# A state-space mixer on one core: the second half's state products move behind half a projection, and their carry behind the convolution

**Profiler page.** How to read it: one execution, slowest core, us unless ns; L and a number is a source line. 1 busy time by engine, 2 the same in 40 slices (tenths; PEclk the granted TensorE clock), 3 DMA queues, 4 the chain that set the end, 5 groups by cost and what they waited for, 6 DMA issues and landing times.

```text
span 1736.0 us, 32360 instructions
## 1 busy us (share of the span) xinstructions
PE 1682.9 (97%) x9984; PEld 1386.1 (80%) x9984; DVE 1402.1 (81%) x2307; ACT 1175.1 (68%) x2444; POOL 876.3 (50%) x653
## 2 busy tenths in 40 slices
PE   6889999999999999999999999999999999999988
PEld 5678878888788887888788887888878887888867
DVE  7779985899849997599966999499984999759984
ACT  3268872788638884488836887378854888358870
POOL 2136660467505664166623666056641667226663
PEclk9999999999999999999999999999999999999999
DMA  3333220322112221222113222122212221123213
GB/s 110 119 132 103 80 71 13 132 92 93 46 73 92 80 81 39 98 89 91 50 37 127 81 92 64 50 96 93 80 45 92 80 92 63 38 103 99 80 56 121
DMA packets 79249, 141.87 MB, mean 82 GB/s; under 512 B 18512, under 2 KB 20560, under 8 KB 77904
## 3 DMA queue, kind: packets, MB, share of 16 engines
q1 hardware_dynamic: 79056, 139.52, 24.5%
HBM read 133.20 MB, written 6.30 MB: 80 GB/s over the span
## 4 chain that ended last, share of the span: by engine, by line
PE 76%; issue 8%; POOL 8%; DVE 2%; ACT 1%; POOLq 0%; DVEq 0%; ACTq 0%
PE ps L777 36%; PE ps L807 20%; PE ps L859 6%; PE ps L846 5%; PE ps L870 5%; PE ps L833 2%; POOL wl L668 2%; POOL xdl L674 2%; POOL gT L689 1%; POOL sqa L698 1%; POOL lm L682 1%; DVE acc L1097 1%; PE ps L786 1%; PE ps L817 1%; PE ps L823 0%
## 5 line engine op out<-in xcount | busy, mean ns | idle before, releaser
L777 PE MATMUL ps<-xnT_hi,wh 128*128 128x512 f32 x1152 | 477.8, 415 | 19.4 <-issue 13.3
L777 PE MATMUL ps<-xnT_hi,wl 128*128 128x512 f32 x1152 | 454.1, 394 | 0.0
L777 PE MATMUL ps<-xnT_lo,wh 128*128 128x512 f32 x1152 | 452.9, 393 | 0.0
L958 ACT ACTIVATE lm<-cb,sTg 128x128 f32<-128x128 f32 x1024 | 324.9, 389 | 114.9 <-PE ps L807 114.9
L689 POOL TENSOR_TENSOR gT<-y,zb 128x512 f32<-128x512 f32 x128 | 243.8, 1905 | 208.7 <-DVE y L1178 208.7
L1097 DVE SCALAR_TENSOR_TENSOR acc<-ps,cpar,acc 128x1023 f32<-128x1023 f32 (+2 forms) x216 | 276.8, 1281 | 48.1 <-ACT acc L938 42.4
L674 POOL TENSOR_TENSOR xdl<-xdt,sTg 128x512 f32<-128x512 f32 x128 | 137.5, 1074 | 282.5 <-DVE xdt L1136 282.1
L777 PEld LDWEIGHTS ps<-xnT_hi,wh 128*128 128x128 f32 x1152 | 218.2, 189 | 69.2 <-issue 30.9
L668 POOL TENSOR_TENSOR wl<-wraw,wh 128x512 fp32r<-128x512 f32 x144 | 187.1, 1300 | 156.8 <-ACT wh L931 156.8
L777 PEld LDWEIGHTS ps<-xnT_hi,wl 128*128 128x128 f32 x1152 | 217.7, 189 | 49.9
L777 PEld LDWEIGHTS ps<-xnT_lo,wh 128*128 128x128 f32 x1152 | 218.8, 190 | 39.3
(11 more groups left out here) (209 smaller groups left out, 3039.2 us busy)
## 6 DMA issues: line engine op xcount, KB each, us to landing
cb<-cum_rows SPq DMA_DIRECT2D x128, 512.0 KB, 3.8
wraw<-wt_in SPq DMA_DIRECT2D x147, 256.0 KB, 2.6
ow<-owt_in SPq DMA_DIRECT2D x8, 2048.0 KB, 7.5
xin<-x_in SPq DMA_DIRECT2D x8, 256.0 KB, 4.7
ffn_factor<-ff SPq DMA_DIRECT2D x8, 256.0 KB, 4.5
xc<-ffn_factor SPq DMA_DIRECT2D x8, 256.0 KB, 2.7
xc<-x_in SPq DMA_DIRECT2D x8, 256.0 KB, 2.9
out<-th SPq DMA_DIRECT2D x8, 256.0 KB, 2.0
```

Source lines behind the costliest of these rows:

```text
L777: mm = pe.matmul(bank(proj_bank(n, h)), wt[:, n % 3, k * P:(k + 1) * P], xt[:, k, sl(h)], start=i == 0, stop=i == 3 * KT - 1)
L958: i = act.activation(lm[:, 2 * h + a, chunk(c)], cb[:, a, chunk(cc)], ACT.Relu, bias=sT[:, 0, cc, 2 * p + a:2 * p + a + 1], scale=-1.0)
```

**Old kernel.**

- time, median of 3: 1742.43 us (1742.03 to 1744.09)
- profiled execution, its own time: 1737.71 us
- its span: 1736.0 us
- PE busy: 1682.9 us (97%)
- PE weight loads busy: 1386.1 us (80%)
- VectorE busy: 1402.1 us (81%)
- ScalarE busy: 1175.1 us (68%)
- GpSimd busy: 876.3 us (50%)
- mean granted TensorE clock: 0.993

**Task.**

```
xn   = layernorm(x)                                   # 1024 tokens x 512
proj = xn @ in_proj_w.T                               # gate z, x, B, C, dt; 128 heads of 64, 8 groups
xBC  = silu(conv4(xBC) + conv_b)                      # causal, 4 taps, per channel
cum  = cumsum(softplus(dt + dt_bias) * A)             # in chunks of tokens
scores  = (C B^T) * exp(cum_i - cum_j) * mask * dt    # per chunk and head
y_intra = scores @ x
states  = (dt * exp(cum_last - cum) * x)^T @ B        # one state per chunk and head
prev    = scan over chunks: exp(cum_last) * prev + state
y_inter = (C * exp(cum)) @ prev
g   = groupnorm((y_intra + y_inter + D*x) * silu(z)) * norm_w
s   = g @ out_w.T
out = x + s * silu(ffn(xn))                           # ffn: low-rank experts, top 2 of 8
```

**Change tried.** The state products of the second half are issued one half of the z projection later on TensorE, behind `intra(p, 0)`; VectorE's carry of them is issued behind the convolution of the next step. In the last step of a group there is no z projection and no convolution, and there only the order of the state products and the intra products changes.

```diff
                     turn_x(g, p, 1)
                     states(g, p, 0)
                     project(g, 4 + 2 * p, 1)
-                    states(g, p, 1)
                     intra(g, p, 0)
                     if more:
                         project(g, 5 + 2 * p, 0)
+                    states(g, p, 1)
                     inter(g, p, 0)
                     if more:
                         project(g, 5 + 2 * p, 1)
...
                     carry(g, p, 0)
                     decayed_scores(g, p, 0, 1)
                     decayed_scores(g, p, 1, 0)
-                    carry(g, p, 1)
                     if more:
                         convolve(g, 3 + p)
+                    carry(g, p, 1)
                     combine(g, p, 0)
                     if more:
                         silu(g, 3 + p)
```

**Forecast.** TensorE was taken to set the pace, VectorE nearly as full, with no work added or removed. Stalls of 3 x 1.1 us x 8 groups, about 26 us more, gave 1764 us, range 1745 to 1777.

**Effect.** Run time went up by 1.0%.

The changed kernel takes 1759.68 us (median of 4, 1756.36 to 1761.19) against 1742.23 us of the kernel before on the same chip: ratio 1.0105, 95% interval 1.009 to 1.012. That is 17.5 us slower. Its profiled execution spans 1756.8 us, at a granted clock of 0.992.

The account below looks back on a forecast made before the run.

Parts of the forecast that it names:

- The time and the sign: Whole kernel: 1764 us, range 1745 to 1777; chances faster 0.09, within 0.2% 0.12, slower 0.79.
- VectorE's hole: VectorE ahead of the convolution: idle about 1.4 us waiting for ScalarE's take, everything after it about 1.05 us later.
- The step that failed: First L1164 multiply on VectorE: half of 2.01 us, ended at about 968.4 already, for TensorE's slot at 968.38.
- slack used up: TensorE's first intra product: comes at 968.38 instead of 969.25, so the slack is gone and VectorE's delay reaches TensorE.
- The place: TensorE's first intra product in the next step: ready at about 987.2 against a slot at 986.1, stall about 1.1 us.
- The sum: TensorE stalls over the eight groups: about three of 1.1 us in each, about 26 us, some perhaps absorbed at group ends.
- every second step is long: Steps within a group: the stall moves ScalarE's next take but one, so it builds up every second step.
- the step that TensorE can do: Loop over eight pairs of heads: TensorE's rows follow without idle time, a step repeating every 17.76 us.

**Why the prediction was right in its number and wrong in part of its chain.**

**Main cause.** The change makes TensorE wait for VectorE in two places, and removes no work. First, the first half's intra products, `intra(p, 0)`, now follow the projection at once and meet a decayed-scores multiply of VectorE that isn't done. Second, with the carry behind the convolution VectorE idles until ScalarE has taken the projection into `acc` (the hole), and everything behind comes late, above all the combination that frees bank 6 for the next intra products. With both taken out (on VectorE the multiply ahead of the first half's carry, on ScalarE the takes 1.2 us earlier) the same order ran in 1731.85 us, 9.7 us under the kernel before; with the multiply's wait alone left it was 17.8 us over it, with the hole alone left 6.3 us over it, and with both, which is the change, 17.5 us over it. The two do not add up; in the steps behind a hole the wait for the multiply goes away. There GpSimd's product `xdl` starts 0.11 us behind the multiply (994.15 against 994.04 us), the multiply takes 0.72 us, and it is done at 994.76 us, ahead of the intra products at 994.91 us. With the hole closed `xdl` is ahead again (994.31 against 994.49 us), and TensorE waits 0.46 us.

**The time and the sign were right.** 1764 us was forecast, in a range of 1745 to 1777 us; 1759.68 us was measured. That it came so close is in part luck, as the sum below shows.

**VectorE's hole was right.** The forecast was that VectorE would idle 1.4 us ahead of the convolution, since ScalarE's take ends 1.4 us after the place where the carry stood. After the change the rows show 0.60 to 1.46 us. Putting the takes earlier closed it to 0.16 us, so it is the take that ends it. Moving the carry alone, with TensorE's old order, cost 27.8 us.

**The step that failed** is the sentence that the multiply "half of 2.01 us, ended at about 968.4 already", just in time for the slot at 968.38 us that the intra products took over from the state products. The 2.01 us are two multiplies of unequal length. In the kernel before, the first has 1.41 us and the second 0.68 us:

```profile
967.40 1.41 DVE L1164 TENSOR_TENSOR lm<-lm,sc 128x512 f32<-128x512 f32 x1
```

```profile
968.73 0.68 DVE L1164 TENSOR_TENSOR lm<-lm,sc 128x512 f32<-128x512 f32 x1
```

So it ended at about 968.8 us (967.40 + 1.41), some 0.4 us behind the slot, with no hole at all. It is the first that is long because GpSimd's `xdl` was under way when it began (the last section). The prediction took this for slack used up and put the whole stall on the hole. But in the first step of a group of the changed kernel, where there is no hole yet, TensorE already waits (0.57 us at 941.01 us), and with the hole closed it waits 0.46 us in every step but the first and the kernel still takes 1761.0 us. What looked like a side effect of the hole is a cost of its own, enough for the whole loss.

**The place was wrong too.** The hole's delay was to reach TensorE at `intra(p, 0)` of the next step. In the changed kernel it arrives earlier, at the second half's intra products, `intra(p, 1)`, of the same step, which need bank 6 (0.36 us at 985.26 us), and right behind them at the next step's turned x, which needs the silu:

```profile
987.47 0.42 PEld L833 LDWEIGHTS ps<-ident,xc 128*128 128x128 f32 x4 [0.20 <-DVE xc L1115]
```

A delay enters at the first instruction that needs the late engine, and here the first one is bank 6's next writer.

**The sum had the wrong terms.** Three stalls of 1.1 us in a group were forecast, 26 us in all. Against before, seven steps of one group (each from its first turned x to the next step's) differ by +0.65, +0.46, +0.38, -0.20, +0.44, -0.18 and +0.43 us: 2.0 us a group, 16 us in all. In the later part every second step is long, as forecast. The steps in between are shorter than before, which the forecast had not: it took 17.76 us for the step that TensorE can do, but with both waits taken out the new order has 17.50 us. A reading of the rows for that, not isolated by a run: in the old place the second half's state products start right behind the end of GpSimd's `xdl` (968.38 us, against 967.20 + 1.06 = 968.26 us) and take 0.87 us, in the new one 0.67 us. The seven steps sum to 123.95 us before and to 122.49 us with both waits out: 1.46 us a group, some 12 us in all, which the new order could give and the two waits eat up. Against those 122.49 us the changed kernel's 125.93 us hold 3.4 us of waits a group, 27.5 us in all. So the forecast's 26 us is near the waits, but by luck: they are five long steps of about 0.65 us, two of them for the multiply, and not three of 1.1 us; and the gain, which the forecast put at nothing, brought the loss down to 17.5 us.

**What stays open.** The multiply ahead of the first carry was not put into the kernel before by itself. Its trace has no wait of TensorE for the multiply, so nothing is expected of it, but that was not measured. Nor was the gain of the new order measured apart from the two edits that take the waits out; ScalarE's edit alone brought the kernel before nothing (1743.34 us beside 1743.19 us).

**What to carry to other kernels.**

Before an engine's instruction is moved earlier, read the end of each thing that it needs singly, and not half of a merged row: 0.4 us of it made one of the two waits here. Before an instruction is moved away from a place, ask what it was filling there: this carry hid 1.4 us of another engine's time, and the engine behind it in the chain paid. When two waits mask each other, taking one out can show nothing (the hole alone: no gain) or a part (the multiply's wait alone: 11.2 us faster), and only a run with both out (27.2 us faster) tells what an order is worth.

**What the runs showed of the hardware.**

**Two elementwise multiplies hold each other up.** The multiply on VectorE (both inputs in SBUF) has 0.68 us when GpSimd is idle, as the second one at 968.73 us above. In the kernel before, GpSimd's `xdl` product starts 0.2 us ahead of the first, keeps its usual 1.05 us, and VectorE's has 1.41 us (967.40 to 968.81 us):

```profile
967.20 1.06 POOL L674 TENSOR_TENSOR xdl<-xdt,sTg 128x512 f32<-128x512 f32 x1
```

In the changed kernel VectorE's starts 0.11 us ahead, has 0.72 us, and GpSimd's has 1.51 us:

```profile
994.04 0.72 DVE L1164 TENSOR_TENSOR lm<-lm,sc 128x512 f32<-128x512 f32 x1
```

```profile
994.15 1.51 POOL L674 TENSOR_TENSOR xdl<-xdt,sTg 128x512 f32<-128x512 f32 x1
```

In both rows the one that comes second is the one that is stretched, by 0.73 and by 0.46 us. It is also why GpSimd's busy time rose: of 34.5 us, 21.8 us are `xdl` (137.5 to 159.3 us) and 12.4 us the scores that GpSimd multiplies itself (82.0 to 94.4 us). The Trainium skill, on the page "SBUF — State Buffer", section "Who interferes with whom", says that a VectorE instruction with two inputs in SBUF contends with a GpSimd instruction that reads SBUF, and "Issue order, not op shape, decides who blocks"; these rows agree.

**TensorE's clock fell behind many of the long waits.** With TensorE's move alone, 1870 to 1890 us were expected and 1960.02 us measured (1977.22 us in the profiled execution). The windows of that kernel's profile around one wait of 2.8 us (from 846 to 849 us), and around the seven steps of two groups (columns: stretch, us, busy us and instructions of PE, PEld, DVE, ACT, POOL, granted clock, DMA share, GB/s):

```profile
834.00:846.00 12.00, 11.54 (x72) 9.31 (x70) 8.38 (x19) 7.20 (x15) 7.98 (x7) 1.00 0.40 132
846.00:849.00 3.00, 0.20 (x3) 0.05 (x2) 2.96 (x4) 0.79 (x1) 0.00 (x0) 1.00 0.00 0
849.00:850.50 1.50, 1.50 (x19) 1.31 (x20) 1.47 (x3) 1.50 (x4) 0.52 (x1) 0.93 0.00 0
850.50:852.00 1.50, 1.50 (x9) 1.50 (x9) 1.50 (x3) 1.50 (x6) 1.50 (x1) 0.50 0.00 0
852.00:853.50 1.50, 1.50 (x7) 1.31 (x6) 0.96 (x3) 1.50 (x5) 0.17 (x1) 0.50 0.00 0
853.50:855.00 1.50, 1.50 (x8) 1.23 (x7) 1.47 (x3) 1.45 (x5) 1.05 (x1) 0.93 0.00 0
1043.07:1198.84 155.77, 134.18 (x815) 111.59 (x814) 118.25 (x210) 104.80 (x233) 82.20 (x60) 0.92 0.23 72
1757.59:1901.83 144.24, 124.07 (x815) 101.96 (x813) 114.87 (x209) 103.47 (x229) 83.19 (x60) 1.00 0.24 76
```

After TensorE had been idle for 2.8 us and had worked again for a little over 1 us, the granted clock went to 0.50, that is from 2.4 to 1.2 GHz, and stayed there in the rows from 850.50 to 853.50 us. Six of the eight groups have a granted clock of 0.90 to 0.92 over their seven steps, which take 155.7 to 157.4 us; the last group kept 1.00 through waits of the same 2.8 us, and its steps take 144.24 us. Against the last group that is 73 us for the six, most of what the profiled execution has over the expectation. So waits of 2.8 us can cost the clock but need not; what decides it stays open. In the change itself TensorE's waits are short (0.3 to 0.6 us in the steps), and its clock (0.992, before 0.993) has no part in the loss.
